# Splitting the four gate chunks of a weight on ScalarE and VectorE instead of ScalarE and GpSimd, in a fused transformer layer on one core

## The chip, the core and the metric

One NeuronCore of a Trainium2 chip runs the whole program. Its engines run side by side, each through its own list of instructions in order: TensorE (PE: matmuls, with its weight loads as PEld), ScalarE (ACT), VectorE (DVE), GpSimd (POOL) and SyncE (SP, which here only issues DMAs). They wait for each other on semaphores. The metric is the device time of one execution in microseconds (us); the kernel before has a median of 1901.56 us over three runs (1901.25 to 1902.65).

## The reference, cut to what matters

```python
x = L0_attn_x                                        # [8, 512, 512] float32
x = x + layernorm(attention(layernorm(x)))           # 16 heads of 32, latent q and kv, rotary
x = x + layernorm(ffn(layernorm(x)))

def ffn(x):                                          # 512 -> 2048 -> 512
    x = fwht(x * SU_ug) / 64
    x_up   = x @ W_up.T   * (Wscale_ug[:2048] * 64)
    x_gate = x @ W_gate.T * (Wscale_ug[2048:] * 64)
    x = silu(x_gate) * x_up
    x = fwht(x * SU_dp) / 64                         # fwht: Walsh-Hadamard transform of the rows
    return x @ W_down.T * (Wscale_dp * 64)
```

The kernel applies the Hadamard transforms to the three weights once, at the start, so that the feed-forward part of each batch is three plain matrix products.

## The kernel before

**Precision.** Nearly every product runs in float16, with each operand split in two: a high half (the value rounded to float16) and a low half (the value minus the high half, rounded to float16). A product is three matmuls: high by high, high by low, low by high. So nearly each tile that comes out of PE is written twice, once high and once low.

**Batches and lists.** There are eight batches of 512 rows. The order of the work on every engine is written out by hand as a list of steps, in three parts: `FRONT` (the weights and the attention of batch 0, into its feed-forward part), `ORDER` (a loop of one batch's length, run six times, in which the feed-forward part of one batch is mixed with the attention of the next; `@1` and `@-1` in a list name the batch after or before), and `BACK` (the end). A step such as `st.7` stands in the lists of several engines, and each engine's part of it waits for the others by semaphores. No scheduler changes these lists.

**Steps named below.** `smax` computes score tiles whose row maxima VectorE takes (line 1494, into `mx`). `st` computes the score tiles again, transposed; ScalarE takes their exponential into `p_hi` (1179), and a second time in float32 (1185 into `p`, 1190 into `ps`), from which GpSimd (1608) and VectorE (1509) make the low halves `p_lo`. `av` multiplies them with the values (961, 964). `proj` makes the rotary queries and keys. `gate`, `up` (both line 1003) and `down` (1028) are the feed-forward products. `warm` is a matmul on the identity that has no use but to keep PE busy.

**The weights, the place of the change.** Each of the three weights is split into chunks of 128x2048 float32 (1 MB), numbered 0 to 11: 0 to 3 are W_down, 4 to 7 W_up, 8 to 11 W_gate. `raw.k` on SP loads chunk k (line 675). `cut.k` splits it: on ScalarE lines 1082 or 1087 multiply it in place by its scales, and line 1090 rounds the result to the high half; on GpSimd line 1577 subtracts, in four pieces of 128x512, and writes the low half. A gate chunk has a scale for each 512 columns, so its first half is four instructions (1087) and not one (1082). Then PE multiplies or transposes the halves (`dy` 828 for W_down, `ut` 854 for the other two), ScalarE copies them out (1096, 1102) and VectorE (1420) for `dy`, PE applies the other half of the Hadamard transform (`dz`, `uh`, both line 840), and ScalarE (1109, 1120) and VectorE (1425, 1434) split the result (`dzh`, `uhh`, `dzl`, `uhl`). The first `gate.0` waits until all 48 of these are done. How large the scales are follows from the maxima of the raw weights, which VectorE takes (`mx`, line 1241, with `ldx` for its own loads); `dsc` and `fsc` make the scales.

**Rooms.** The chunks 8, 10 and 11 lie in the same room (`x2T`), chunk 9 in a part of `gate_w`; the low halves counted by the semaphore `cut_lo` free a room for the next load: `raw.10` waits for the low half of chunk 8, and `raw.11` for that of chunk 10.

Of the kernel before, what the change touches and what calls it, by code (L numbers as in the profile page):

```python
# [66 lines left out]
        up.11@-1 st.30 st.31 proj.3.1 down.9@-1 av.3.0 st.32 st.33 gate.12@-1 up.12@-1 st.34 gate.13@-1 av.3.1
        st.35 up.13@-1 down.10@-1 st.36 down.11@-1 st.37 st.38 gate.14@-1 up.14@-1 st.39 smax.3.0 av.4.0
        smax.3.1 smax.3.2 smax.3.3 down.12@-1 gate.15@-1 smax.3.4 smax.3.5 c.1@1 smax.3.6 st.40 up.15@-1 av.4.1
        st.41 c.0@1 proj.0.0@1 smax.3.7 smax.3.8 gate.16@-1 up.16@-1 st.42 smax.3.9 smax.3.10 down.13@-1  # L70
        smax.3.11 down.14@-1 smax.3.12 smax.3.13 gate.17@-1 smax.3.14 st.43 smax.3.15 up.17@-1 st.44 st.45
        proj.0.1@1 down.15@-1 gate.18@-1 st.46 st.47 up.18@-1 av.5.0 gate.19@-1 st.48 st.49 av.5.1 st.50
        up.19@-1 proj.1.0@1 gate.20@-1 up.20@-1 smax.0.0@1 smax.0.1@1 down.16@-1 smax.0.2@1 down.17@-1
        smax.0.3@1 st.51 smax.0.4@1 down.18@-1 down.19@-1 st.52 st.53 smax.0.5@1 gate.21@-1 st.54 up.21@-1 st.55
        st.56 av.6.0 gate.22@-1 smax.0.6@1 av.6.1 st.57 up.22@-1 gate.23@-1 smax.0.7@1 down.20@-1 smax.0.8@1
        up.23@-1 smax.0.9@1 smax.0.10@1 down.21@-1 st.58 smax.0.11@1 gate.24@-1 st.59 st.60 up.24@-1 gate.25@-1
        st.61 st.62 up.25@-1 down.22@-1 st.63 proj.1.1@1 av.7.0 smax.0.12@1 gate.26@-1 smax.0.13@1 smax.0.14@1
        up.26@-1 smax.0.15@1 down.23@-1 av.7.1 v.0@1 v.1@1 v.2@1 gate.27@-1 down.24@-1 v.3@1 up.27@-1 down.25@-1
        st.0@1 st.1@1 gate.28@-1 up.28@-1 st.2@1 st.3@1 gate.29@-1 o.0 st.4@1 up.29@-1 smax.1.0@1 down.26@-1
        gate.30@-1 smax.1.1@1 st.5@1 o.1 smax.1.2@1 down.27@-1 up.30@-1 smax.1.3@1 gate.31@-1 smax.1.4@1  # L80
        up.31@-1 st.6@1 st.7@1 o.2 av.0.0@1 proj.2.0@1 smax.1.5@1 down.28@-1 down.29@-1 smax.1.6@1 smax.1.7@1
        o.3 smax.1.8@1 smax.1.9@1 down.30@-1 av.0.1@1 smax.1.10@1 down.31@-1 st.8@1 st.9@1 gate.0 up.0 gate.1
        smax.1.11@1 smax.1.12@1 up.1 gate.2 st.10@1 proj.2.1@1 up.2 st.11@1 gate.3 up.3 smax.1.13@1 smax.1.14@1
        down.0 st.12@1 smax.1.15@1
    """,
    ACT="""
        exp.13 exq.6 tanh.3@-1 exr.6 hid.2@-1 exp.14 norm.0 exp.15 tanh.4@-1 exr.7 hid.3@-1 yl.0@-1 exq.7 tk.2.1
        hid.4@-1 exp.16 exr.8 exp.17 exq.8 exp.18 exr.9 tanh.5@-1 exp.19 exq.9 exp.20 exr.10 yn.2@-1 tanh.6@-1
        exp.21 exq.10 xn.0@1 hid.5@-1 hid.6@-1 tanh.7@-1 exp.22 exp.23 hid.7@-1 exr.11 exq.11 tanh.8@-1 exp.24
        exp.25 exq.12 xn.1@1 norm.1 exr.12 tk.3.0 hid.8@-1 tanh.9@-1 exp.26 exp.27 exq.13 exp.28 hid.9@-1 exr.13  # L90
        exr.14 tanh.10@-1 exp.29 exq.14 xn.2@1 exp.30 exp.31 exr.15 norm.2 exq.15 tanh.11@-1 exp.32 hid.10@-1
        exp.33 exr.16 hid.11@-1 tk.3.1 exq.16 xn.3@1 tanh.12@-1 exp.34 exp.35 exq.17 exr.17 yl.1@-1 tanh.13@-1
        hid.12@-1 exp.36 exr.18 exp.37 exq.18 exp.38 exr.19 exp.39 exq.19 yn.3@-1 norm.3 tanh.14@-1 c.1@1 exp.40
        hid.13@-1 hid.14@-1 exr.20 c.0@1 tanh.15@-1 exp.41 exq.20 norm.4 exp.42 exr.21 tk.0.0@1 tanh.16@-1
        hid.15@-1 exp.43 exq.21 exp.44 exp.45 exq.22 exr.22 tanh.17@-1 exp.46 exp.47 exq.23 exr.23 tk.0.1@1
        exp.48 exp.49 exq.24 hid.16@-1 hid.17@-1 exp.50 tanh.18@-1 exr.24 exr.25 fe.0@-1 tanh.19@-1 fe.1@-1
        hid.18@-1 norm.5 hid.19@-1 tanh.20@-1 exp.51 tk.1.0@1 exq.25 exp.52 exr.26 exp.53 exq.26 exp.54
        hid.20@-1 exp.55 exq.27 exr.27 exp.56 tanh.21@-1 exr.28 exp.57 exq.28 hid.21@-1 tanh.22@-1 tanh.23@-1
        exp.58 exr.29 hid.22@-1 hid.23@-1 exp.59 exq.29 tanh.24@-1 exp.60 norm.6 exr.30 exp.61 exq.30 exp.62
        tanh.25@-1 exp.63 exq.31 hid.24@-1 exr.31 hid.25@-1 v.0@1 v.1@1 v.2@1 tanh.26@-1 v.3@1 tanh.27@-1  # L100
# [1584 lines left out]
```

## Time and profile before

| stage of the profiled execution | us | PE busy | ACT busy | DVE busy | POOL busy |
|---|---|---|---|---|---|
| until the first matmul | 26.84 | 0 | 3.69 | 18.52 | 7.75 |
| until the first `dy` (W_down in halves) | 58.41 | 45.57 | 40.98 | 48.66 | 38.89 |
| until 200 us | 114.75 | 107.24 | 88.20 | 94.44 | 51.13 |
| 200 to 285 us: the gate chunks | 85.00 | 74.98 | 84.56 | 56.03 | 48.23 |
| until `gate.0` of batch 0 | 48.37 | 47.82 | 36.05 | 28.01 | 20.77 |
| the loop, into batch 7 | 1424.83 | 1424.71 | 847.53 | 968.65 | 736.97 |
| the end, until the last matmul | 131.00 | 130.94 | 34.04 | 36.57 | 36.68 |
| after the last matmul | 9.30 | 0 | 1.55 | 2.31 | 3.62 |

The span of the profiled execution, from its first to its last instruction, is 1898.5 us; its own time is 1900.29 us, 1.8 us more. The median of the runs shown, 1901.56 us, lies 1.27 us above that. A stage is to be read by the engine whose busy time comes near its length. Times in the trace are from the start of the span.

### The profile page before, as it was taken

What the parts mean: (1) busy time and instruction counts of PE and PEld (TensorE: products, weight loads), DVE (VectorE), ACT (ScalarE), POOL (GpSimd) and SP (SyncE); (2) the same over time, 40 slices, a digit from 0 to 9 for tenths busy, and PEclk for the clock granted to TensorE, in tenths of its full rate; (3) what the DMA queues carried; (4) which work ended last, traced back from release to release, by engine and by line L of the source; (5) the groups of instructions that cost most, each with busy time, mean ns of one, the idle gap of its engine ahead of it and who ended that gap; (6) DMA issues with size and microseconds to landing.
All of it is one profiled execution on the core that took longest, in us unless ns stands there. A gap on an engine that the chain in (4) does not pass through costs nothing.

```text
span 1898.5 us, 46307 instructions
## 1 busy us (share of the span) xinstructions
PE 1831.3 (96%) x18248; PEld 1286.3 (68%) x18248; DVE 1253.2 (66%) x2669; ACT 1136.6 (60%) x2003; POOL 944.0 (50%) x1026
## 2 busy tenths in 40 slices
PE   3799899999999999999999999999999999999998
PEld 1466455777677766777677776777677767776775
DVE  7897665777567765766577766766676766664232
ACT  4668997566556554666566654666466656664222
POOL 3635654455356445555465445545455536444332
PEclk9899999999999999999999999999999999999999
DMA  8856432463355423653455334642455335332332
GB/s 238 253 156 146 129 71 50 116 134 74 84 143 124 98 73 95 146 112 79 96 145 119 100 68 127 138 94 64 116 136 127 79 80 144 91 84 79 106 95 84
DMA packets 351960, 213.16 MB, mean 112 GB/s; under 512 B 284160, under 2 KB 285440, under 8 KB 350720
## 3 DMA queue, kind: packets, MB, share of 16 engines
q1 hardware_dynamic: 343536, 198.72, 43.5%
q10 hardware_dynamic: 8208, 11.48, 1.9%
q8 instruction: 146, 2.39, 0.5%
q14 instruction: 70, 0.57, 0.1%
HBM read 122.06 MB, written 20.98 MB: 75 GB/s over the span
## 4 chain that ended last, share of the span: by engine, by line
PE 88%; ACT 4%; POOL 2%; DVE 2%; issue 2%; DMA 2%; SPq 0%; POOLq 0%; ACTq 0%; DVEq 0%
PE ps L1003 36%; PE ps L1028 18%; PE ps L950 6%; PE ps L939 5%; PE ps L961 5%; PE ps L929 5%; PE ps L995 4%; PE ps L964 3%; PE ps L840 2%; PE ps L898 2%; POOL up_w L1577 1%; PE ps L828 1%; PE ps L908 1%; ACT p_hi L1179 1%; PE ps L921 1%
## 5 line engine op out<-in xcount | busy, mean ns | idle before, releaser
L1179 ACT ACTIVATE p_hi<-ps,exp_scale 128x512 f16<-128x512 f32 x512 | 344.3, 690 | 247.4 <-PE ps L950 247.0
L1494 DVE TENSOR_REDUCE mx<-ps 128x1 f32<-128x512 f32 x512 | 335.9, 686 | 152.3 <-PE ps L939 149.4
L1608 POOL TENSOR_TENSOR p_lo<-p,p_hi 128x512 f16<-128x512 f32 x256 | 296.5, 1158 | 274.7 <-ACT p L1185 223.8
L1003 PE MATMUL ps<-x2T,gate_w 128*128 128x256 f16 x3072 | 377.4, 273 | 0.0
L1003 PE MATMUL ps<-x2T,up_w 128*128 128x256 f16 x3072 | 377.3, 273 | 0.0
L1028 PE MATMUL ps<-room 128*128 128x512 f16 x1536 | 367.7, 379 | 0.0
L1003 PEld LDWEIGHTS ps<-x2T,gate_w 128*128 128x128 f16 x3072 | 298.4, 98 | 58.8 <-issue 4.0
L1003 PEld LDWEIGHTS ps<-x2T,up_w 128*128 128x128 f16 x3072 | 299.2, 98 | 50.2 <-issue 1.9
L1636 POOL TENSOR_TENSOR room<-room 128x256 f16<-128x256 f32 x256 | 172.2, 676 | 300.3 <-ACT room L1215 298.7
L1509 DVE TENSOR_TENSOR p_lo<-ps,p_hi 128x512 f16<-128x512 f32 x256 | 173.8, 687 | 171.3 <-ACT ps L1190 138.9
L1028 PEld LDWEIGHTS ps<-room 128*128 128x128 f16 x1536 | 148.6, 97 | 155.3 <-POOL room L1636 1.0
L1210 ACT ACTIVATE room<-ps,half_gate 128x256 f32<-128x256 f32 x256 | 121.9, 477 | 120.7 <-PE ps L1003 117.7
L1540 DVE SCALAR_TENSOR_TENSOR room<-room,ps 128x256 f32<-128x256 f32 x256 | 106.3, 415 | 129.4 <-ACT room L1210 129.0
L1215 ACT ACTIVATE room<-room 128x256 f16<-128x256 f32 x256 | 104.8, 417 | 145.1 <-PE ps L1028 117.2
L939 PE MATMUL ps<-kT,qT 96*128 96x512 f16 x512 | 171.3, 387 | 9.7 <-DMA qT<-tok 4.5
L1185 ACT ACTIVATE p<-ps,exp_scale 128x512 f32<-128x512 f32 x256 | 177.7, 694 | 1.2 <-POOL p_lo L1608 0.9
L950 PE MATMUL ps<-qT,kT 128*128 128x256 f16 x1024 | 171.6, 273 | 5.6 <-DVE mx L1494 1.8
L1190 ACT ACTIVATE ps<-ps,exp_scale 128x512 f32<-128x512 f32 x256 | 169.2, 668 | 2.1
L950 PEld LDWEIGHTS ps<-qT,kT 128*128 128x128 f16 x1024 | 93.6, 98 | 59.0 <-issue 11.3
L1581 POOL TENSOR_TENSOR rs<-ve,mhalf 128x1 f32<-128x1 f32 x128 | 69.8, 552 | 102.6 <-DVE ve L1446 93.0
L1514 DVE RECIPROCAL nsc<-ps 128x256 f32<-128x256 f32 x64 | 112.1, 1751 | 5.6 <-POOL oT L1614 3.1
L1542 DVE SCALAR_TENSOR_TENSOR room<-ps,room 128x256 f32<-128x256 f32 x256 | 108.7, 424 | 8.8
(197 smaller groups left out, 2527.7 us busy)
## 6 DMA issues: line engine op xcount, KB each, us to landing
room<-down_mid SPq DMA_DIRECT2D x256, 256.0 KB, 3.0
xr<-in_x SPq DMA_DIRECT2D x34, 256.0 KB, 3.6
y_mid<-xr SPq DMA_DIRECT2D x32, 256.0 KB, 2.5
room<-y_mid ACTq DMA_DIRECT2D x32, 256.0 KB, 3.2
xa<-in_x SPq DMA_DIRECT2D x30, 256.0 KB, 3.0
out<-room SPq DMA_DIRECT2D x24, 256.0 KB, 2.1
x2T<-in_W_gate SPq DMA_DIRECT2D x5, 1024.0 KB, 5.4
gate_w<-in_W_down SPq DMA_DIRECT2D x4, 1024.0 KB, 5.9
```

The costliest lines, as they stand in the source:

```text
L939: nc.tensor.matmul(work[k], qT[0:STACK, g % 2, t, h, :], kT[0:STACK, g % 2, :, h, :], start=True, stop=True).then_inc(sm_filled.sem, 1)
L950: mm = nc.tensor.matmul(work[k][:, hh * HALF:(hh + 1) * HALF], kT[:, g % 2, kt, 2 * j + hh, :], qT[:, g % 2, 2 * qh:2 * qh + 2, 2 * j + hh ...
L1003: mm = nc.tensor.matmul(ffn_ps[i % 2][:, half * HALF:(half + 1) * HALF], weights[:, chunks[j // 4], kt, pw, j % 4 * P:(j % 4 + 1) * P], x2 ...
L1028: mm = nc.tensor.matmul(down_ps[t], hid[:, i % 2, ph, t * P:(t + 1) * P], wr[:, i % WB, pw, :], start=j == n == 0, stop=j == NJ - 1 and n ...
L1179: nc.scalar.activation(hi_buf(b, U)[:, 2 * j:2 * j + 2, :].rearrange("p h q -> p (h q)"), work[k], ACT.Exp, scale=exp_scale[:, 0:1]).then_ ...
L1185: nc.scalar.activation(p32[:], work[k], ACT.Exp, scale=exp_scale[:, 0:1]).then_inc(p_right.sem, 1)
L1190: nc.scalar.activation(work[k], work[k], ACT.Exp, scale=exp_scale[:, 0:1]).then_inc(p_left.sem, 1)
L1210: nc.scalar.activation(act[:, i % 2, :], ffn_ps[i % 2][:, 0:HALF], ACT.Tanh, scale=half_gate[:, 0:1]).then_inc(tanh_done.sem, 1)
L1494: nc.vector.tensor_reduce(mx[:, t, h:h + 1], work[k], AX.X, ALU.max).then_inc(sm_freed.sem, 1)
L1509: nc.vector.tensor_tensor(lo, work[k], hi, ALU.subtract).then_inc(st_freed.sem, 1)
L1608: nc.gpsimd.tensor_tensor(lo, p32[:], hi, ALU.subtract).then_inc(p_low.sem, 1)
L1636: nc.gpsimd.tensor_tensor(hid[:, i % 2, 1, :], act[:, i % 2, :], hid[:, i % 2, 0, :], ALU.subtract).then_inc(h_lo.sem, 1)
```

## The change

Chunks 0 to 7 are split as before. For the gate chunks 8 to 11, a constant `FUSED = 8` switches ScalarE to four instructions that read the raw rows, multiply by the scales and write the float16 high half at once (line 1088 of the changed kernel); the second pass of line 1090 is gone for them, and so is the wait for the first pass. VectorE makes the low half, in four instructions that multiply the raw rows by the same scales and subtract the high half (a new step `cut` in its lists, line 1433 there). GpSimd has no part in these four chunks any more. All the lists of all engines are written anew.

```diff
@@ ScalarE, cut_ @@
-                    ins = nc.scalar.activation(raw[k], raw[k], ACT.Copy, scale=factor)
+                    ins = nc.scalar.activation(raw[k] if k < FUSED else cut[k][:, 0, :], raw[k], ACT.Copy, scale=factor)
                 else:
                     for j in range(4):
                         cols = slice(j * 512, (j + 1) * 512)
                         n = 4 * (k - 8) + j
-                        ins = nc.scalar.activation(raw[k][:, cols], raw[k][:, cols], ACT.Copy, scale=small["gscale"][:, n:n + 1])
+                        dst = raw[k] if k < FUSED else cut[k][:, 0, :]
+                        ins = nc.scalar.activation(dst[:, cols], raw[k][:, cols], ACT.Copy, scale=small["gscale"][:, n:n + 1])
+                if k >= FUSED:
+                    ins.then_inc(cut_hi, 1)
+                    return
                 ins.then_inc(r_scaled, 1)
@@ VectorE, new @@
+            def cut_(b, k):
+                dve.wait_ge(cut_hi, k + 1)
+                if k == FUSED > 0:
+                    dve.wait_ge(cut_lo, k)
...
+                    for j in range(4):
+                        cols = slice(j * 512, (j + 1) * 512)
+                        n = 4 * (k - 8) + j
+                        ins = stt(out=cut[k][:, 1, cols], in0=raw[k][:, cols], scalar=small["gscale"][:, n:n + 1],
+                                  in1=cut[k][:, 0, cols], op0=ALU.mult, op1=ALU.subtract)
+                    ins.then_inc(cut_lo, 1)
@@ the lists: one line of FRONT for GpSimd before, one for VectorE now @@
-        low.26 low.27 norm.5 cut.9 cut.10 tok.1.0@1 low.28 low.29 low.30 norm.6 proj.1.1@1 low.31 norm.7
...
+        proj.0.1@1 low.22 low.23 uhl.5 uhl.6 norm.5 low.24 low.25 uhl.7 uhl.8 cut.8 uhl.9 proj.1.0@1 low.26
```

In ScalarE's list, chunk 8 of the kernel before stands between the work on the score tiles (`p_hi`, `p`, `ps`) and a W_up half (`up_w`); `x2T` is the raw chunk, `room` its scales:

```order
L1179 ACTIVATE p_hi<-ps,exp_scale 128x512
L1185 ACTIVATE p<-ps,exp_scale 128x512
L1120 ACTIVATE up_w<-ps,room 128x512
L1087 ACTIVATE x2T<-x2T,room 128x512 x4
L1090 ACTIVATE gate_w<-x2T 128x2048
L1120 ACTIVATE up_w<-ps,room 128x512
L1179 ACTIVATE p_hi<-ps,exp_scale 128x512 x3
```

The same place in ScalarE's list of the changed kernel:

```order
L1189 ACTIVATE p<-ps,exp_scale 128x512
L1194 ACTIVATE ps<-ps,exp_scale 128x512
L1124 ACTIVATE up_w<-ps,room 128x512
L1088 ACTIVATE gate_w<-x2T,room 128x512 x4
L1183 ACTIVATE p_hi<-ps,exp_scale 128x512 x3
L1194 ACTIVATE ps<-ps,exp_scale 128x512 x2
L1124 ACTIVATE up_w<-ps,room 128x512
```

The 2048-wide row is gone, and the four rows of 512 write `gate_w` (the high half) and no longer `x2T`.

In VectorE's list, the place behind the row maxima of the next batch's first group, before:

```order
L1494 TENSOR_REDUCE mx<-ps 128x1 x7
L1500 TENSOR_SCALAR tok<-mx 128x16
L1501 SCALAR_TENSOR_TENSOR tok<-mx,tok 128x16
L1434 SCALAR_TENSOR_TENSOR gate_w<-ps,room,gate_w 128x512
L1509 TENSOR_TENSOR p_lo<-ps,p_hi 128x512
```

And now:

```order
L1514 TENSOR_REDUCE mx<-ps 128x1 x5
L1520 TENSOR_SCALAR tok<-mx 128x16
L1521 SCALAR_TENSOR_TENSOR tok<-mx,tok 128x16
L1433 SCALAR_TENSOR_TENSOR gate_w<-x2T,room,gate_w 128x512 x4
L1529 TENSOR_TENSOR p_lo<-ps,p_hi 128x512
L1454 SCALAR_TENSOR_TENSOR gate_w<-ps,room,gate_w 128x512 x2
```

The low half of chunk 10 has come in as four rows, behind the maxima and ahead of a low half of the score tiles.

In SP's list, the loads of the chunks 10 and 11 (`x2T<-in_W_gate`) among the transposes of queries and keys of the next batch, before:

```order
L675 DMA x2T<-in_W_gate 128x4x512
L745 DMA_TRANSPOSE qT<-tok 128x16x128
L675 DMA x2T<-in_W_gate 128x4x512
L745 DMA_TRANSPOSE qT<-tok 128x16x128
L745 DMA_TRANSPOSE kT<-tok 128x16x128
```

And now:

```order
L675 DMA x2T<-in_W_gate 128x4x512
L745 DMA_TRANSPOSE qT<-tok 128x16x128 x2
L745 DMA_TRANSPOSE kT<-tok 128x16x128
L745 DMA_TRANSPOSE qT<-tok 128x16x128
L675 DMA x2T<-in_W_gate 128x4x512
```

The load of chunk 11 has moved behind three more transposes, two of them those of the next batch's second group.

## Rows read from the trace of the kernel before

**Rows 1.** Busy time by stage; columns as named, then granted clock and DMA.
```profile
core 0: us, PE busy (x) PEld busy (x) DVE busy (x) ACT busy (x) POOL busy (x), PEclk, DMA share, GB/s
85.25:200.00 114.75, 107.24 (x1317) 74.86 (x1318) 94.44 (x178) 88.20 (x134) 51.13 (x48) 0.99 0.65 163
200.00:285.00 85.00, 74.98 (x787) 41.82 (x786) 56.03 (x94) 84.56 (x120) 48.23 (x44) 1.00 0.34 86
285.00:333.37 48.37, 47.82 (x382) 26.26 (x381) 28.01 (x57) 36.05 (x54) 20.77 (x21) 1.00 0.23 56
333.37:1758.20 1424.83, 1424.71 (x14537) 1026.56 (x14536) 968.65 (x2083) 847.53 (x1569) 736.97 (x811) 1.00 0.45 105
...
1889.20:1898.50 9.30, 0.00 (x0) 0.00 (x0) 2.31 (x10) 1.55 (x2) 3.62 (x4) 0.62 0.15 56
```

**Rows 2.** What PE waited for from 200 to 285: total us, times, longest.
```profile
PE ps L950 <- DVE mx L1494: 1.8, 5, 0.9
PE ps L950 <- DVE p_lo L1509: 1.3, 3, 0.8
...
PE ps L854 <- POOL gate_w L1577: 1.1, 1, 1.1
...
PE ps L950 <- DVE rb L1485: 0.2, 1, 0.2
PE ps L939 <- DVE mx L1494: 0.2, 1, 0.2
```

**Rows 3.** Timeline of ScalarE at chunk 8: start, us, instructions, count.
```profile
227.64 0.74 ACT L1120 ACTIVATE up_w<-ps,room 128x512 f16<-128x512 f32 x1
228.21 2.61 ACT L1087 ACTIVATE x2T<-x2T,room 128x512 f32<-128x512 f32 x4
230.86 1.91 ACT L1090 ACTIVATE gate_w<-x2T 128x2048 f16<-128x2048 f32 x1
232.67 0.67 ACT L1120 ACTIVATE up_w<-ps,room 128x512 f16<-128x512 f32 x1
```

**Rows 4.** Low halves on GpSimd: duration ns min/median/max, first and last start.
```profile
L1577 POOL TENSOR_TENSOR gate_w<-x2T,gate_w x8: 1146/1154/1157, 232.8 to 267.8; 128x512 f16<-128x512 f32 x8
```

**Rows 5.** VectorE with two inputs in SBUF, same columns; then GpSimd's timeline there.
```profile
L1338 DVE SCALAR_TENSOR_TENSOR bias_qk<-p_hi,scale,bias_qk x1: 1315/1315/1315, 44.6 to 44.6; 1x512 f16<-1x512 f32 x1
L1338 DVE SCALAR_TENSOR_TENSOR bias_o<-p_hi,v,bias_o x1: 743/743/743, 56.3 to 56.3; 1x512 f16<-1x512 f32 x1
...
L1501 DVE SCALAR_TENSOR_TENSOR tok<-mx,tok x32: 229/231/1193, 85.3 to 1688.1; 128x16 f16<-128x16 f32 x32
...
42.93 2.43 POOL L1571 TENSOR_TENSOR att_w<-gate_w,att_w 128x512 f16<-128x512 f32 x2 [3.76 <-ACT att_w L1054]
```

**Rows 6.** Timelines at GpSimd's first low halves: start, us; idle before in brackets.
```profile
63.47 1.91 ACT L1090 ACTIVATE up_w<-gate_w 128x2048 f16<-128x2048 f32 x1
64.98 1.27 POOL L1596 TENSOR_TENSOR ra<-ra,rb 128x512 f32<-128x512 f32 x1 [1.43 <-DVE rb L1485]
66.21 8.96 POOL L1577 TENSOR_TENSOR up_w<-gate_w,up_w 128x512 f16<-128x512 f32 x8
85.25 3.21 PE L828 MATMUL ps<-ident,up_w 128*128 128x128 f16 x32 [2.06 <-POOL up_w L1577]
```

**Rows 7.** Timeline of VectorE, 47 to 60 us.
```profile
47.20 2.29 DVE L1241 TENSOR_REDUCE room<-x2T 128x1 f32<-128x2048 f32 x1
...
55.18 0.69 DVE L1443 BATCH_NORM_STATS2 st<-xa 128x6 f32<-128x512 f32 x1 [3.06 <-DMA xa<-in_x]
59.01 0.68 DVE L1383 TENSOR_REDUCE room<-ot 128x3 f32<-128x384 f32 x1 [0.24 <-DMA ot<-max_mid]
```

**Rows 8.** SP's queue in 237 to 292 us, and such loads' median to landing.
```profile
268.96 0.38 SPq L675 DMA_DIRECT2D x2T<-in_W_gate  x1
291.41 1.98 SPq L745 DMA_TRANSPOSE qT<-tok  x1
...
x2T<-in_W_gate SPq DMA_DIRECT2D x5, 1024.0 KB, 5.4
```

More of the change, by code:

```diff
@@ L67 @@
[L67 to L76, printed above, removed]
@@ L190 @@
+        smax.1.11@1 smax.1.12@1 gate.2 proj.2.1@1 st.10@1 st.11@1 up.2 gate.3 up.3 smax.1.13@1 smax.1.14@1
+        down.0 st.12@1 smax.1.15@1 st.13@1 gate.4 up.4 st.14@1 st.15@1 down.1 down.2 av.1.0@1 st.16@1 st.17@1
+        st.18@1 av.1.1@1 gate.5 up.5 st.19@1 st.20@1
     """,
     ACT="""
[L192 to L193 removed]
@@ new lines @@
+        exp.22 exp.23 dyh.12 exq.11 exr.11 xn.2@1 norm.1 dzh.7 dzh.8 dyh.13 exp.24 exr.12 exp.25 exq.12 tk.3.0
+        exp.26 dyh.14 exr.13 exp.27 exq.13 exp.28 dzh.9 exr.14 dzh.10 xn.3@1 dyh.15 exp.29 exq.14 dzh.11 ue.0
+        cut.5 ue.1 exp.30 c.1@1 exr.15 norm.2 ue.2 exp.31 exq.15 dzh.12 exp.32 exp.33 exr.16 exq.16 dzh.13
+        tk.3.1 exp.34 ue.3 exr.17 exp.35 exq.17 exp.36 dzh.14 exr.18 exp.37 exq.18 ue.4 c.0@1 cut.6 ue.5 dzh.15
+        uhh.0 exp.38 exp.39 exq.19 norm.3 tk.0.0@1 ue.6 exr.19 uhh.1 exp.40 exp.41 exq.20 exr.20 ue.7 uhh.2
@@ new lines @@
+        cut.7 exp.42 norm.4 exr.21 ue.8 uhh.3 uhh.4 ue.9 exp.43 exq.21 ue.10 exp.44 exp.45 exq.22 ue.11 exr.22
+        uhh.5 exp.46 exp.47 exq.23 exr.23 uhh.6 cut.8 exp.48 exp.49 exp.50 exr.24 exr.25 uhh.7 ue.12 uhh.8
+        exp.51 ue.13 exq.24 tk.0.1@1 uhh.9 norm.5 exq.25 exp.52 ue.14 exr.26 exp.53 exq.26 uhh.10 ue.15 exp.54
+        exp.55 exr.27 ue.16 exq.27 cut.9 uhh.11 uhh.12 ue.17 tk.1.0@1 exp.56 ue.18 exr.28 uhh.13 exp.57 exq.28
+        uhh.14 cut.10 uhh.15 ue.19 exp.58 exp.59 exr.29 exq.29 exp.60 uhh.16 exr.30 ue.20 uhh.17 exp.61 exq.30
@@ new lines @@
+        ue.21 ue.22 exp.62 ue.23 norm.6 exp.63 exq.31 exr.31 uhh.18 uhh.19 ue.24 v.0@1 v.1@1 tk.1.1@1 norm.7
+        exp.0@1 exp.1@1 exr.0@1 exq.0@1 uhh.20 exp.2@1 exp.3@1 uhh.21 exq.1@1 exr.1@1 ue.25 exp.4@1 exr.2@1
+        uhh.22 ue.26 oe.0 uhh.23 cut.11 ue.27 v.2@1 v.3@1 uhh.24 uhh.25 ue.28 oe.1 ue.29 exp.5@1 exq.2@1 exp.6@1
+        exp.7@1 exq.3@1 ue.30 uhh.26 exr.3@1 uhh.27 ue.31 yn.0 oe.2 uhh.28 uhh.29 exp.8@1 yn.1 exp.9@1 exr.4@1
+        uhh.30 exq.4@1 tk.2.0@1 uhh.31 tanh.0 oe.3 hid.0 tanh.1 exp.10@1 exp.11@1 hid.1 exr.5@1 tanh.2 exq.5@1
@@ L1415, in fsc @@
                 link(ts(eps_f[:], small["f_own"][:, 1:2], small["f_own"][:, 1:2], EPS, ALU.mult, ALU.mult))
+            def cut_(b, k):
+                dve.wait_ge(cut_hi, k + 1)
+                if k == FUSED > 0:
+                    dve.wait_ge(cut_lo, k)
+                if k < 8:
+                    factor = small["dscale"][:, k:k + 1] if k < 4 else small["rscale"][:, 0:1]
+                    stt(out=cut[k][:, 1, :], in0=raw[k], scalar=factor, in1=cut[k][:, 0, :],
+                        op0=ALU.mult, op1=ALU.subtract).then_inc(cut_lo, 1)
+                else:
+                    for j in range(4):
[4 more added lines that the diff above has]
+                    ins.then_inc(cut_lo, 1)
             def dyl(b, n):
```

464 lines of the change are left out of this document (228 added, 236 removed).

## The prediction

> **What bounds the kernel now.** I read the busy times by stage first, since PE's 96% over the whole span hides that its limits differ. In the loop, which is three quarters of the span, PE is busy for 1424.71 of 1424.83 us [rows 1]: there PE's own work sets the time, and an engine that gets less to do gives nothing. Behind the last matmul lie 9.30 us that the change doesn't touch. So a gain can only come from ahead of `gate.0` of batch 0, at 333.37 us. The same PE steps stand ahead of `gate.0` in both kernels' lists, only mixed otherwise; what counts is how long PE stands idle among them.
>
> That idle time lies mostly in two stages. From 85.25 to 200 us PE lacks 7.5 us (114.75 less 107.24), from 200 to 285 us it lacks 10.0 (85.00 less 74.98), from 285 to `gate.0` only 0.55 [rows 1]. In the middle one, ScalarE is busy for 84.56 of 85.00 us, VectorE for 56.03, GpSimd for 48.23 [rows 1]. ScalarE is the bound there, and this is the stage in which the gate chunks are cut. The view of PE's waits in this stage [rows 2] tells what ended the idle time: eleven groups, 8.9 us in all. Of these, VectorE's row maxima and its rotary part are 1.8, 0.2 and 0.2, GpSimd's cut of an earlier W_up chunk (a `gate_w` row, but chunk 6) is 1.1, and the rest are results of ScalarE or low halves that follow a second exponential on ScalarE.
>
> **What goes from ScalarE.** A gate chunk holds ScalarE from 228.21, the start of its four scalings, to 232.67, when the next step starts: 4.46 us [rows 3]. The new form is four instructions of 512 columns that read the same float32 and write float16. The trace has both halves of that, apart: four 512-wide scalings, and a float16 rounding. The scalings take 2.61 us from first start to last end, and the half of line 1120 ahead of them started 0.57 before the first; four at that spacing are 2.28. I take 2.3, bounds 2.28 and 2.65 (the start of line 1090 less the start of 1087, the wait between the two passes with it). So a chunk gives back 2.16 us, four give 8.6; with the upper bound 1.81 each, 7.2. Since ScalarE is full there, it comes earlier by that much from one step to the next, and PE, which waits on it, could gain as much.
>
> **What is late next.** PE has 10.0 us to gain there. Of that, 2.2 (VectorE's maxima and rotary part) and 1.1 (GpSimd's chunk 6, which stays as it is) do not hang on ScalarE [rows 2]. They remain: 10.0 less 3.3 is 6.7. That is below the 8.6 that ScalarE gives, so 6.7 is the term. It is 0 at the least if other waits take the place, and at the most the whole 10.0.
>
> **What comes to VectorE.** Sixteen instructions of 128x512 with two inputs in SBUF. The nearest row by form is that of `bias_o`, two SBUF inputs, 512 columns, if on one partition: 743 ns. But its twin for `bias_qk` took 1315 [rows 5]. It started at 44.6, while GpSimd worked from 42.93 to 45.36, whereas that of `bias_o` had GpSimd nearly to itself; and the small instruction of line 1501, which reads two SBUF tensors as well, takes 231 ns as a rule and 1193 once [rows 5]. So such an instruction waits for most of what is left of a GpSimd instruction that has begun: 0.57 of 0.77 us in the first case, up to 0.96 of one that lasts 1.155. That is 0.743 each without meeting one, 11.9 in all, and at most 16 times 0.96 more, 15.4. GpSimd, without its gate pieces, is busy for about 45% of the stage (48.23 less three chunks of 4.6, of 78); at that share, with 0.4 as the mean wait of one that meets it, the estimate is 0.18 each and 2.9 in all. I take 14.8, nearer to the free price, since most meet nothing. PE's waits on VectorE in this stage are 3.5 us (1.8, 1.3, 0.2, 0.2) with 56.03 us of work on it [rows 1, 2]; 14.8 more at that rate are 0.9 more. I take 0.9 off the gain: 5.8. For chunk 10 the four rows come ahead of a low half of the score tiles, which an `av` of PE waits for: 3 us, hidden if PE's work ahead of that `av` covers it, and the bound of this term if not.
>
> The Trainium skill, "GPSIMD Engine Reference", section "Key points", says that GpSimd shares its SBUF interfaces with VectorE and contends with VectorE instructions that have two SBUF inputs; the 1315 beside the 743 agrees. By the rule alone, with no price for a meeting, one would have to take the change for a bad one.
>
> **What goes from GpSimd.** Sixteen pieces of 1.155 us [rows 4], 18.5 us. GpSimd is not the bound there, so I give it nothing. But its low halves of the score tiles no longer stand behind a chunk, which is a bit of the waits already counted.
>
> **The early part.** All lists are new, so the part ahead of 200 us can shift too. PE's first `dy`, at 85.25, waits for GpSimd's first sixteen pieces, which start at 66.21 behind a rotary sum of 1.27; ScalarE's high half was there at 65.38 [rows 6]. Now the pieces of three chunks stand ahead of that sum, then the sum, then the last chunk: the start can come 0.8 earlier, the sum counts 1.27 among them, but a low half of the keys (1.1, as one such piece [rows 4]) has gone behind: 65.4 and sixteen pieces (17.9) and 1.25 give 84.6. Against this, the scales that all this waits for may come later. On ScalarE two more pairs of weight halves stand ahead of the first latent, four instructions at the 0.65 of one scaling (2.61 by four, [rows 3]), 2.6 us; on VectorE one more maximum of a chunk, 2.29, stands ahead of `dsc`; there, 3.06 and 0.24 us of idle time can take it up, and a statistics row of 0.69 has gone behind [rows 7]. 4.9 less 3.3 less 0.7 is 0.9 later. Together 85.5: I take 0 for the early part, with -1.7 (no delay at all, and the sum of maxima of the small transfer sooner) and +2 as bounds.
>
> **The late load.** The load of chunk 11 now stands behind the next batch's transposes; the last of these was issued at 291.41 and takes 1.98 to issue, the load was issued at 268.96 before, and takes 5.4 to land [rows 8]. On the new clock that is 291.4 less 5.8, then 2.0, 0.4 and 5.4: 293.4. The list has moved chunk 11's cut on ScalarE behind ten more halves and exponentials as well, and from 285 on ScalarE has 12.3 us to spare of 48.37 [rows 1]. So I count 0; the bound is one landing, 5.4, if ScalarE stands waiting for it and everything queued behind its `cut.11` (`ue.27`, the values' high halves, `uhh.24`) makes PE wait.
>
> **The sum.** Own time of the profiled execution 1900.29 (span 1898.5 and 1.8 around it), less 6.7, plus 0.9, early part 0, late load 0: 1894.5. The median of the runs shown lies 1.27 higher: 1895.8.
>
> **Rivals.** (1) *The relief goes into other waits.* ScalarE's list runs ahead, but PE's steps there form chains: a result goes from PE to ScalarE to VectorE and back through one PSUM bank, and the length of such a chain doesn't shrink when ScalarE is less full. For it: only 3.7 us of the 8.9 are waits on ScalarE itself; VectorE's part, 3.5 with its low halves, grows with its new work. Against it: ScalarE's 99.5%. At a gain of 1 to 3 us the time is about 1899.5. (2) *VectorE becomes the bound, by meeting GpSimd.* If every new instruction meets one, VectorE has 56.03, 11.9 and 15.4, or 83.3 us, in a stage that should last 79: the stage shortens by 1.7 at the most, and as VectorE also waits for PE and ScalarE there, hardly at all: 1900 to 1902. For it: 1315 beside 743, and that the list puts each chunk's four one behind the other, so that one delay moves three more. Against it: only one of 32 of line 1501 reached 1.19, and GpSimd is idle half the time. The rule of the Trainium skill named above is this rival's. (3) *Slower: the loop loses its tightness.* All lists of the loop are new as well. It had 0.12 us of idle PE in 1424.83. A wait of w in the new loop comes back six times. From w = 1.0 us it eats the 5.8; from 1.6 the kernel is slower by over 0.2%; at 2.0 it is 1907.8. For it: the fifth of its eight `av` now follows directly on its last score tile, where a row-maximum product lay between. Against it: that `av` starts on tiles that are older, and the spare time of the other engines in the loop is large (ScalarE 847.53, VectorE 968.65 of 1424.83). (4) *The change gives more than this*, because GpSimd's release takes the 1.1 and VectorE's list is better mixed: the whole 10.0, 1891.6.
>
> **How the numbers follow.** A change below 0.2%, 3.8 us, can't be told from none here. The forecast, a gain of 3.8 to 9 us, gets 0.58; rival 4 gets 0.06; rival 1 gets 0.17; rival 2 gets 0.08; rival 3 gets 0.11, of which 0.02 within 0.2%. That makes faster 0.64, same 0.27, slower 0.09. The range of 8 in 10 takes in the forecast with its bounds (all of the 10.0 and 1.7 early: 1889.9) and the rivals 1 and 2 up to 1902: 1890.0 to 1902.0, leaving out most of rival 3 and the edges.
>
> **What would show it.** In the changed profile, a gate chunk on ScalarE lasts about 2.3 us with no 2048-wide row behind it; VectorE's new rows are near 0.74 us, some up to 1.7 beside GpSimd; no cut of a gate chunk on GpSimd. The first `dy` starts at 85 give or take 2; `gate.0` starts at about 327.6; in the stage of the gate chunks, PE's idle time is near 4.2 us, and ScalarE still nearly full. The loop has no idle PE, and each of its turns takes as long as before. It is wrong if `gate.0` comes at 331 or later, or if the loop's stage is longer than 1424.8 and some tenths.

## The result: slower by 0.26%, and the profile after

Over 20 runs the changed kernel has a median of 1906.71 us (1902.64 to 1912.85), the kernel before, over 20 runs beside them, 1902.36. The ratio, taken from all the runs and not from the two medians, is 1.0026, with a 95% interval of 1.0020 to 1.0033. The forecast was a gain of 5.8 us; the median moved 4.35 us the other way. The profiled execution of the changed kernel took 1902.68 us, near the fastest of its runs, 2.4 us more than that of before.

The busy times by stage, in the columns of [rows 1], show that the forecast gain is there, and that it is lost again:

```profile
85.25:200.00 114.75, 105.83 (x1308) 73.76 (x1308) 96.40 (x174) 88.61 (x135) 53.34 (x50) 0.98 0.67 159
200.00:285.00 85.00, 80.58 (x843) 46.77 (x840) 67.62 (x112) 82.05 (x124) 37.96 (x34) 1.00 0.37 75
285.00:327.00 42.00, 41.98 (x343) 23.41 (x343) 29.29 (x59) 31.36 (x48) 15.87 (x16) 1.00 0.33 91
327.00:1760.50 1433.50, 1425.53 (x14535) 1024.89 (x14533) 981.34 (x2083) 851.78 (x1569) 732.45 (x811) 1.00 0.46 105
```

In the stage of the gate chunks PE stands idle for 4.42 us (85.00 less 80.58) where it was 10.0, and the first matmul of `gate.0` comes at 326.57 instead of 333.21: 6.6 us earlier. From 85.25 to 200 us PE lacks 8.92 us, where it lacked 7.51; the sum had 0 for that. Of the waits of [rows 2], in the same view and columns, these lead now:

```profile
PE ps L939 <- DVE mx L1514: 1.0, 2, 0.6
PE ps L950 <- DVE p_lo L1529: 0.8, 1, 0.8
PE ps L854 <- POOL gate_w L1597: 0.5, 1, 0.5
```

But in the loop PE lacks 7.97 us (1433.50 less 1425.53), where it lacked 0.12. TensorE's clock has no part in that: the granted clock in the loop's row is 1.00, the level of 2.4 GHz, in both traces. The view of PE's waits in the loop (total us, times, longest) names what it waits for:

```profile
PE ps L950 <- DMA qT<-tok: 6.2, 6, 1.4
PE ps L939 <- DMA qT<-tok: 1.7, 2, 0.9
```

The 6.2 us are six waits, one in nearly each turn, always at the same step, `st.16`. It needs the queries of the second group, transposed once more with their row maxima in them (`stq.1`). The timeline of the second turn shows the way there: VectorE writes the maxima into `tok` (first fence), SP issues (second), and PE waits (third).

```profile
549.06 0.62 DVE L1521 SCALAR_TENSOR_TENSOR tok<-mx,tok 128x16 f16<-128x16 f32 x1
```

```profile
549.37 0.48 SPq L762 DMA_DIRECT2D y_mid<-xr  x1
551.39 0.32 SPq L701 DMA_DIRECT2D room<-down_mid  x1
551.76 0.91 SPq L710 DMA_DIRECT2D xa<-in_x  x2
552.79 3.35 SPq L745 DMA_TRANSPOSE qT<-tok  x1
```

```profile
559.65 0.60 PE L950 MATMUL ps<-qT,kT 128*128 128x256 f16 x4 [1.09 <-DMA qT<-tok]
```

The maxima are ready at 549.7. SP stands at a weight load (`wl.4`, line 701), which has to wait until `down.0` is done, then issues two loads of the next batch's rows (`xl.0`, `xl.1`, line 710), and only then the transpose: 3.1 us behind the maxima. The DMA view gives its time from issue to landing (last number):

```profile
qT<-tok SPq DMA_TRANSPOSE x1, 6.7
```

In the kernel before, the same places of the second turn read:

```profile
557.55 0.23 DVE L1501 SCALAR_TENSOR_TENSOR tok<-mx,tok 128x16 f16<-128x16 f32 x1
```

```profile
556.14 0.32 SPq L701 DMA_DIRECT2D room<-down_mid  x1
557.88 2.09 SPq L745 DMA_TRANSPOSE qT<-tok  x1
560.02 1.03 SPq L710 DMA_DIRECT2D xa<-in_x  x1
```

```profile
565.31 0.38 PE L950 MATMUL ps<-qT,kT 128*128 128x256 f16 x2
```

```profile
qT<-tok SPq DMA_TRANSPOSE x1, 5.2
```

There the transpose is issued 0.1 us behind the maxima, lands in 5.2 us, and PE comes to `st.16` 2.2 us after that (565.31 less 557.88 less 5.2).

The two turns can be laid over each other at their `up.0`, before (first fence) and now (second):

```profile
543.29 1.47 PE L1003 MATMUL ps<-x2T,up_w 128*128 128x256 f16 x12
```

```profile
537.67 1.47 PE L1003 MATMUL ps<-x2T,up_w 128*128 128x256 f16 x12
```

From there, the issue comes 0.5 us later (15.1 after 14.6), as the new lists have the maxima ready earlier in the turn (12.0 us after `up.0` instead of 14.5); the landing takes 1.5 longer (6.7 after 5.2); and PE wants `st.16` 1.1 earlier (at 20.9, its start less its wait, after 22.0). Together 3.1 us against a cover of 2.2: a wait of about 1 us.

### The profile page after: what moved, and what is told of

Its sections match the earlier page's. It is cut to its first block, busy times and chain, and to the rows that moved or that the text cites. A ratio compares the mean times of both kernels' runs of the same rounds, so it can differ in the third digit from the quotient of the medians.

```text
span 1900.8 us, 46304 instructions
## 1 busy us (share of the span) xinstructions
PE 1833.0 (96%) x18248; PEld 1286.2 (68%) x18248; DVE 1279.3 (67%) x2685; ACT 1132.4 (60%) x1999; POOL 924.3 (49%) x1010
## 4 chain that ended last, share of the span: by engine, by line
PE 86%; ACT 4%; DMA 4%; DVE 2%; issue 1%; SPq 1%; POOL 1%; POOLq 0%; ACTq 0%; DVEq 0%
PE ps L1003 34%; PE ps L1028 17%; PE ps L939 6%; PE ps L950 6%; PE ps L929 5%; PE ps L995 4%; PE ps L961 4%; DMA qT<-tok 3%; PE ps L964 2%; PE ps L840 2%; PE ps L898 2%; PE ps L828 1%; PE ps L908 1%; ACT p_hi L1183 1%; DMA xa<-in_x 1%
## 5 line engine op out<-in xcount | busy, mean ns | idle before, releaser
L1616 POOL TENSOR_TENSOR ra<-ra,rb 128x512 f32<-128x512 f32 x64 | 81.6, 1274 | 77.9 <-DVE rb L1505 60.2
```

## Experiments

A turn is the time from one `up.0` to the next; "waits for qT" are PE's from the first `gate.0` to 1760 or 1770 us. Where the turns 2 to 6 are all near 208.34, the wait stands outside them: in the first turn with all transposes given room, in the seventh in the others. The medians are over 4 to 20 runs. Ratios are to the kernel before on the same chip, from all runs of both.

| kernel | first `gate.0` | turns 2 to 6 | waits for qT | median us | ratio, 95% interval |
|---|---|---|---|---|---|
| before | 333.21 | 208.34 | 0 | 1902.36 | |
| changed | 326.57 | 209.28 to 210.72 | 8.0 | 1906.71 | 1.0026 (1.0020 to 1.0033) |
| changed, second trace | 325.83 | 209.83 to 210.76 | 11.4 | 1906.89 | 1.0031 (1.0019 to 1.0043) |
| `stq.1` ahead of the loads | 327.85 | 208.45 to 209.73 | 4.4 | 1899.45 | 0.9986 (0.9977 to 0.9994) |
| and `wl.4`, `tok.0.1` | 325.78 | 208.85 to 209.90 | 0.8 | 1900.52 | 0.9985 (0.9977 to 0.9994) |
| all transposes given room | 324.76 | 208.33 | 0.4 | 1893.01 | 0.9961 (0.9948 to 0.9975) |
| PE's `down.2` ahead | 327.20 | 208.72 to 209.55 | 4.9 | 1904.35 | 1.0017 (1.0006 to 1.0028) |
| before, with the two moves | 333.33 | 208.34 to 212.23 | 8.6 | 1907.89 | 1.0039 (1.0026 to 1.0053) |
| orders alone | 337.98 | 209.28 to 211.30 | 9.6 | 1916.14 | 1.0072 (1.0059 to 1.0084) |
| split alone | 338.48 | 208.34 | 1.0 | 1908.03 | 1.0031 (1.0019 to 1.0043) |
| split alone, later places | 341.77 | 208.34 | 0.7 | 1910.17 | 1.0048 (1.0034 to 1.0061) |
| ScalarE's part alone | 330.42 | 208.34 to 208.71 | 1.3 | 1899.46 | 0.9989 (0.9980 to 0.9998) |
| VectorE's part alone | 340.94 | 208.34 | 0.9 | 1910.12 | 1.0046 (1.0032 to 1.0060) |
| room, less on VectorE | 326.74 | 208.33 | 0 | 1893.95 | 0.9960 (0.9947 to 0.9974) |

### The loop: is it SP's queue?

**`stq.1` ahead of the two loads**, in SP's list of the loop:

```diff
-        xl.0@1 xl.1@1 stq.1 stk.2.0 stk.2.1
+        stq.1 xl.0@1 xl.1@1 stk.2.0 stk.2.1
```

> The changed kernel with one step moved in SP's list of the loop: the transpose stq.1 goes ahead of the two loads xl.0 and xl.1 of the next batch's rows. Theory A (SP's queue): in the changed kernel VectorE has the row maxima for stq.1 ready at 549.7 us of the second turn, but SP issues it at 552.79, behind wl.4 (which waits for down.0) and these two loads, and it lands at 559.65 with 512 KB of loads ahead of it; st.16 waits 1.1 to 1.4 us in each turn. Then the wait at st.16 falls under 0.5 us in each turn, the loop's idle PE from 8.0 to 2 us or less, and the median from 1906.7 to 1897 to 1902. Theory B (PE's own new order, or another engine, sets the loop): the wait stays or moves to the next step, the median is 1905 to 1908.

The median fell to 1899.45, below that of before. SP's timeline of the second turn:

```profile
553.60 0.32 SPq L701 DMA_DIRECT2D room<-down_mid  x1
554.04 2.94 SPq L745 DMA_TRANSPOSE qT<-tok  x1
557.02 1.06 SPq L710 DMA_DIRECT2D xa<-in_x  x2
```

```profile
qT<-tok SPq DMA_TRANSPOSE x1, 4.6
```

Issue came 0.9 us earlier in the turn, and the landing took 4.6 us instead of 6.7: the two loads had cost 3 us together, most of it behind the issue. The waits at `st.16` went from 6.2 us in six to 1.0 in one. That one wait is in the seventh turn, whose list (`BACK`) is unchanged; in turns 2 to 6 there is none. Theory A held for this step, but not to the end: with 3.4 us at other steps, PE's waits are still over 4 us, more than the 2 expected.

```profile
PE ps L939 <- DMA qT<-tok: 3.4, 3, 1.8
PE ps L950 <- DMA qT<-tok: 1.0, 1, 1.0
```

**Ahead of `wl.4` too, and `tok.0.1` earlier on GpSimd.**

`wl.4` crosses the border of the loop, from the end of SP's list to its start (and so from the end of `FRONT` and into `BACK`, which the diff leaves out).

```diff
@@ SP @@
-        xl.0@1 xl.1@1 stq.1 stk.2.0 stk.2.1
...
-        fe.2@-1 wl.3 fe.3@-1 oe.3 wl.4
+        stq.1 wl.4@-1 xl.0@1 xl.1@1 stk.2.0 stk.2.1
...
+        fe.2@-1 wl.3 fe.3@-1 oe.3
@@ GpSimd @@
-        low.22 fs.0@-1 hid.16@-1 fs.1@-1 low.23 norm.4 tok.0.1@1
+        low.22 fs.0@-1 fs.1@-1 tok.0.1@1 hid.16@-1 low.23 norm.4
```

> As the first, and stq.1 goes ahead of wl.4 as well (wl.4 is moved over the border of the loop, behind stq.1), and on GpSimd tok.0.1 (the rotary rows behind the transpose that smax.0.0 waits for) goes ahead of a hidden half, a low half and a norm. Theory A: both places at which PE waits in the loop (st.16 6.2 us in six turns, smax.0.0 1.7 in two) are gone, each turn lasts 208.34 as in the kernel before, and the median is 1894 to 1897, what the forecast gave. Theory B: each turn lasts 209.3 or more, and the median is 1904 or more.

The waits for qT were down to 0.8 us, but the turns stayed at 208.85 or more, and the median, 1900.52, missed the 1894 to 1897. The second move had made a wait of its own: `low.23` now stood behind `tok.0.1` on GpSimd, and an `av` waited for it in each turn, 0.3 us of the 0.5 by which these turns are longer than 208.34; the rest isn't shown.

```profile
PE ps L961 <- POOL p_lo L1628: 1.6, 6, 0.3
PE ps L939 <- DMA qT<-tok: 0.8, 2, 0.6
```

**Every late transpose given room.** As the last, with `tok.0.1` behind `low.23`, and three more places of SP's list:

```diff
-        ln1.2@1 wl.13@-1 stk.3.0 stk.3.1
+        ln1.2@1 stk.3.0 stk.3.1 wl.13@-1
-        wl.17@-1 wl.18@-1 stk.0.1@1 rl.0
+        wl.17@-1 stk.0.1@1 wl.18@-1 rl.0
-        rl.1 wl.29@-1 stk.1.1@1
+        rl.1 stk.1.1@1 wl.29@-1
```

> The changed kernel with every late transpose of queries and keys in the loop given room in SP's queue: stq.1 ahead of wl.4, xl.0 and xl.1; stk.3.0 and stk.3.1 ahead of wl.13; stk.0.1 ahead of wl.18; stk.1.1 ahead of wl.29; and on GpSimd tok.0.1 behind low.23, ahead of hid.16 and norm.4. Theory A (only the transposes make the new loop wait): the waits of PE for qT in the loop, 7.9 us in the changed kernel, are 1 us or less in all, each turn is 208.4 to 208.7 us, and the median is 1893 to 1897. Theory B (the new lists wait in other places too, which come out when these are gone): turns of 209 us or more, and a median of 1899 or more.

Theory A, fully: five turns of 208.33, one wait left, in the first turn, and a median of 1893.01; by the ratio 0.39% faster than before. The view of PE's waits in the loop, whole:

```profile
PE ps L938 <- DMA qT<-tok: 0.4, 1, 0.4
```

This kernel beats both. It differs from the changed one only in where five transposes on SP and two steps on GpSimd (`tok.0.1` and `hid.16`) stand in the lists, so these places cost some 13 us: 13.7 between 1906.71 and 1893.01, 12.8 with the medians of before on the two chips, 1902.36 and 1901.49, taken off.

**PE's side.** The new list of PE also asks for `st.16` earlier: `down.2` has gone behind it.

```diff
-        gate.5 st.16@1 st.17@1 down.2 av.1.1@1
+        gate.5 down.2 st.16@1 st.17@1 av.1.1@1
```

> The changed kernel with one step moved in PE's list of the loop: down.2 (1.3 us) goes ahead of st.16 and st.17, as in the kernel before; SP's list stays. Theory A: st.16 comes 1.3 us later in the turn and its wait of 0.9 to 1.5 us falls under 0.4, the loop's idle PE from 8.0 to 3 us or less, and the median from 1906.7 to 1898 to 1903. Theory B (PE's order has no part in it): the wait moves with the step, and the median is 1905 or more.

Half of it held. In turns 2 to 6 the wait at `st.16` is gone but for 0.4 us once; in its place a smaller wait came at a later score step, for a low half of VectorE (2.3 us in the five turns from the third on). The first turn took 213.55 with waits of its own, and the median of 1904.35 is above the range given.

```profile
PE ps L949 <- DMA qT<-tok: 2.8, 2, 2.4
PE ps L949 <- DVE p_lo L1528: 2.3, 5, 0.5
PE ps L938 <- DMA qT<-tok: 2.1, 2, 1.2
```

**The same wait made in the kernel before**, by two moves and none else:

```diff
@@ SP @@
-        xl.0@1 wl.3@-1 rl.3@-1 wl.4@-1 stq.1 xl.1@1 stk.2.0
+        wl.3@-1 rl.3@-1 wl.4@-1 xl.0@1 xl.1@1 stq.1 stk.2.0
@@ PE @@
-        gate.5@-1 down.2@-1 st.16 st.17 av.1.1
+        gate.5@-1 st.16 st.17 down.2@-1 av.1.1
```

> The kernel before with two moves that the new lists of the loop make, and no other: on SP the loads xl.0 and xl.1 right ahead of stq.1 (they stood before wl.3 and behind stq.1), on PE down.2 behind st.16 and st.17 (it stood ahead of them). Theory A: stq.1 is issued at the same time of the turn, 13.4 us behind up.0, lands in 6.3 to 7 us instead of 4.6 to 5.4, and st.16 wants it 1.3 us earlier, at 19.5: PE waits 0.3 to 1.0 us in each turn, the turn becomes 208.7 to 209.4, the median 2 to 6 us above that of before, and gate.0 stays at 333. Theory B: the loop stays at 208.34 and the median within 1.5 us of before.

The loop that had no wait got 8.6 us of them, all at this step, and the median rose to 1907.89. Issue stayed at 14.6 us behind `up.0` in both kernels (not 13.4, as the expectation has it); the landing took 8.4 us in the second turn, and between 5.3 and 8.4 in the five, against the 6.3 to 7 expected. So the waits were longer than foreseen in four of the turns, and absent in one.

```profile
556.63 0.91 SPq L710 DMA_DIRECT2D xa<-in_x  x2
558.00 4.06 SPq L745 DMA_TRANSPOSE qT<-tok  x1
```

```profile
566.58 0.60 PE L950 MATMUL ps<-qT,kT 128*128 128x256 f16 x4 [2.28 <-DMA qT<-tok]
```

**The changed kernel again**, unchanged.

> The changed kernel as it is, for a second trace and for times on the chip of the three others. Theory A: gate.0 at 326 to 328, waits for qT in the loop of 6 us or more in all, at st.16 in most turns and at the first row maxima of a group in some; the time of the execution goes with the sum of these waits (1902.7 with 7.9 us of them in the first trace), so a slower one shows more of them and nothing else. Theory B: a slower execution has the same waits and is longer elsewhere.

```profile
PE ps L950 <- DMA qT<-tok: 8.3, 7, 1.6
PE ps L939 <- DMA qT<-tok: 3.1, 3, 1.3
```

This execution took 1905.45 us, 2.77 more than the first. Its waits for qT are 3.4 us longer (11.4 less 8.0) and its `gate.0` is 0.74 earlier: 2.7. So in these two traces the difference between executions of this kernel is that of the waits and of the start; the spread of its runs, 10 us against 4.5 for those of before and 3.8 for the five with all transposes given room, is in keeping with it.

### Ahead of the loop: the split or the order?

**The orders alone**: `FUSED = 12` in the changed kernel, no `cut` on VectorE, and GpSimd's four steps put back where the high halves are ready (the diff shows one of the four).

```diff
-        FUSED = 8
+        FUSED = 12
@@ GpSimd, FRONT @@
-        norm.4 low.24 tok.0.1@1
+        norm.4 cut.8 low.24 tok.0.1@1
```

> The changed kernel's lists with the old split: ScalarE in two passes, GpSimd makes the low halves of chunks 8 to 11 (put into its list where their high halves are ready), no cut on VectorE. Theory F (the new split itself gives the gain ahead of gate.0): gate.0 comes 5 to 7 us later than in the changed kernel, at 332 to 334 us, and the median is 5 to 7 us above its 1906.7, 1912 to 1914. Theory O (the new order gives it): gate.0 stays at 327 to 329, and the median within 2 us of 1906.7. Either way the loop waits as in the changed kernel, some 8 us or more in six turns.

Theory F, and by more than it said: `gate.0` at 337.98, 11.4 us later than with the new split, and 4.8 later than before, with GpSimd's steps at the places chosen here.

**The split alone**: all lists of before, only GpSimd's four steps gone and VectorE's four in.

```diff
@@ VectorE, FRONT @@
-        uhl.4 low.23 uhl.5
+        uhl.4 low.23 cut.8 uhl.5
-        low.27 smax.0.0@1
+        low.27 cut.9 smax.0.0@1
-        smax.0.7@1 uhl.13
+        smax.0.7@1 cut.10 uhl.13
-        uhl.18 norm.7
+        uhl.18 norm.7 cut.11
```

> The lists of the kernel before with the new split: ScalarE writes the high halves of chunks 8 to 11 at once, VectorE makes their low halves at the place in its old list where the high half is ready, GpSimd has none of them. Theory F (the split itself gives the gain): gate.0 at 327 to 329, each turn of the loop 208.34, and the median 5 to 6.5 us below that of before, 1896 to 1897. Theory O (the order gives the gain): gate.0 at 331 or later, and the median within 2 us of that of before.

Neither theory: `gate.0` came at 338.48, 5.3 us later than before. ScalarE is no longer full, and PE is busy for less than the 74.98 of before:

```profile
200.00:285.00 85.00, 72.05 (x737) 40.99 (x739) 61.42 (x104) 75.66 (x112) 33.66 (x31) 0.98 0.29 80
```

The timelines of VectorE and PE at chunk 9 show one of the places. The four new rows stand ahead of the row maxima, and PE can't write the next score tile until they are taken:

```profile
255.25 3.36 DVE L1433 SCALAR_TENSOR_TENSOR room<-gate_w,room 128x512 f16<-128x512 f32 x4
258.53 2.67 DVE L1514 TENSOR_REDUCE mx<-ps 128x1 f32<-128x512 f32 x4
```

```profile
259.27 0.39 PE L939 MATMUL ps<-kT,qT 96*128 96x512 f16 x1 [2.76 <-DVE mx L1514]
```

**The split alone, at later places**: the same lists, with each `cut` behind the step that precedes it in the changed kernel.

```diff
@@ VectorE, FRONT @@
-        uhl.8 uhl.9
+        uhl.8 cut.8 uhl.9
-        uhl.12 low.28
+        uhl.12 cut.9 low.28
-        mtok.0@1 uhl.17
+        mtok.0@1 cut.10 uhl.17
-        smax.1.2@1 ys.0
+        smax.1.2@1 cut.11 ys.0
```

> The lists of the kernel before with the new split, as in the run of the split alone, but VectorE's four cuts later, at the neighbours that they have in the changed kernel: cut.8 behind uhl.8, cut.9 behind uhl.12, cut.10 behind mtok.0, cut.11 behind smax.1.2. Theory P (the loss of the split alone came from the places that were chosen on VectorE, ahead of row maxima and low halves for which PE waits): gate.0 at 327 to 331 instead of 338.5, median 1896 to 1900. Theory I (split and order need each other: the old lists of PE and ScalarE can't use the time that ScalarE gets back): gate.0 at 333 or later, median 1902 or more.

Worse, 341.77: theory I so far as these two sets of places go. Other places in the old lists weren't tried.

**ScalarE's part alone and VectorE's part alone**, in the lists of before. For VectorE's part the places are those of the split alone, and the scale in its instruction is 1.

The first is the code of the changed kernel with every list of before, unedited, and `cut` on no list of VectorE. The second is the split alone with this edit:

```diff
-        FUSED = 8
+        FUSED = 12
@@ VectorE, cut_ @@
-                        ins = stt(out=cut[k][:, 1, cols], in0=raw[k][:, cols], scalar=small["gscale"][:, n:n + 1],
+                        ins = stt(out=cut[k][:, 1, cols], in0=raw[k][:, cols], scalar=1.0,
```

> The lists of the kernel before, all of them, and only ScalarE's part of the change: four instructions write the high half of a gate chunk at once, GpSimd makes the low halves at its old places with its old instructions (it subtracts from rows that are no longer scaled, so the low halves of these four chunks have wrong values), VectorE has nothing new. Theory R (what ScalarE gives back reaches PE in the old order, as the sum had it): gate.0 at 326 to 329 us, 4 to 7 us earlier than before, and the median 1895 to 1898. Theory I (the old order of PE can't use it): gate.0 within 1.5 us of 333.3, and the median within 2 us of before.

> The lists of the kernel before with ScalarE's two passes as they were, and only VectorE's part: the sixteen rows of low halves on VectorE at the places of the run of the split alone, none on GpSimd. By the forecast's price (0.9 us for 14.8 us more on VectorE) gate.0 comes at 333 to 335. Theory V (the rows stand on VectorE ahead of row maxima and low halves for which PE waits, and each four cost PE 2 to 3 us): gate.0 at 339 to 346, and the median 1908 to 1915.

ScalarE's part alone brings `gate.0` forward by 2.8 us, to 330.42, between the two theories; VectorE's part alone (which takes GpSimd's sixteen pieces away too, and whose rows took 0.68 us instead of 0.74) puts it back by 7.7, to 340.94, theory V. Together that is +4.9, and the split alone measured +5.3: in the old order the two parts add up. The waits of PE with VectorE's part alone lead with VectorE's own results:

```profile
PE ps L840 <- DVE up_w L1454: 3.6, 2, 1.9
PE ps L939 <- DVE mx L1514: 2.9, 3, 2.5
```

**Less on VectorE in the new order**, in the kernel whose transposes have room:

```diff
                     for j in range(4):
+                        if j == 0:
+                            dve.memset(cut[k][:, 1, :3 * 512], 0.0)
+                        if j < 3:
+                            continue
```

> The kernel with the room in SP's queue (median 1893.0, gate.0 at 324.76), with VectorE's part of the gate chunks cut down: of the four rows of a chunk three are one write of zeros, so three quarters of these low halves are left out of the computation. VectorE has some 7 us less ahead of gate.0. By the forecast's price (0.9 for 14.8) it is 0.3 to 0.6 us faster, 1892.0 to 1893.0. If VectorE's rows delay PE in the new lists as in the old ones, gate.0 comes 2 us or more earlier, and the median is 1891 or less.

The median, 1893.95, isn't lower than 1893.01, and the first `gate.0` (326.74) lies within the 324.76 to 327.85 that the six other traces of the new order and split show. The write of zeros took 0.70 us, so VectorE had 5.2 us less, not 7. PE's waits from 200 us to `gate.0` are the same in kind and size, among them:

```profile
PE ps L938 <- DVE mx L1517: 1.0, 2, 0.6
PE ps L949 <- DVE p_lo L1532: 0.8, 1, 0.8
```

So in the new order VectorE's new rows have no price that can be seen here. The intervals of the two ratios, 0.9961 and 0.9960, leave room for some 2 us, and a quarter of the rows was still there.

## Where the prediction was right and where it failed

**The step that failed** is the one on the loop. The sum counted nothing for it: it took the loop to have no idle PE and each turn to take as long as before, though all lists of the loop were new. The loop has 8 to 11 us of idle PE, and the six turns are 8.4 us longer, which is the second of the prediction's own signs of being wrong. The cover that it lost is the 2.2 us between the landing of `stq.1` and `st.16`. The text on the order followed the load of chunk 11 in SP's list, but not the loop's own transposes past the loads that were moved ahead of them. The sum of the profiled execution with that term: 1900.29, less 6.6 for `gate.0`, plus 8.4 that the six turns from the first `up.0` to the last but one are longer (1258.9 less 1250.5), plus 0.5 behind them, is 1902.6, and 1902.68 was measured.

**Rival 3** had the mechanism, a wait that comes back in each turn, and nearly the size: it put w at 1.6 us for a loss of over 0.2%, and the turns are 1.4 longer on average (8.4 by 6). It had the wrong place, `av.4`, where the traces of the changed kernel show no wait, and a small chance, 0.11. Its argument against itself, that ScalarE and VectorE have time to spare in the loop, is true and doesn't touch a DMA queue.

**The bound.** That the stage from 200 to 285 us was ScalarE's, that PE's idle time would fall to about 4.2 and that `gate.0` would come near 327.6 is what the profile shows: 4.42 and 326.57. (The 327.6 counts from 333.37, the border of a stage; `gate.0` itself started at 333.21 before.) ScalarE's timeline at the chunks 8 and 11 (as [rows 3]), the start of chunk 11 before, and VectorE's new rows (ns min/median/max, as [rows 5]):

```profile
229.69 2.70 ACT L1088 ACTIVATE gate_w<-x2T,room 128x512 f16<-128x512 f32 x4
232.14 1.98 ACT L1183 ACTIVATE p_hi<-ps,exp_scale 128x512 f16<-128x512 f32 x3
293.30 2.57 ACT L1088 ACTIVATE room<-x2T,room 128x512 f16<-128x512 f32 x4
```

```profile
281.61 2.56 ACT L1087 ACTIVATE x2T<-x2T,room 128x512 f32<-128x512 f32 x4
```

```profile
L1433 DVE SCALAR_TENSOR_TENSOR gate_w<-x2T,room,gate_w x8: 741/742/1647, 238.1 to 276.8; 128x512 f16<-128x512 f32 x8
L1433 DVE SCALAR_TENSOR_TENSOR room<-gate_w,room x4: 742/742/743, 254.6 to 256.6; 128x512 f16<-128x512 f32 x4
L1433 DVE SCALAR_TENSOR_TENSOR room<-x2T,room x4: 747/747/752, 295.9 to 297.9; 128x512 f16<-128x512 f32 x4
```

**Its working was only half right.** It took the gain as a property of the split: 6.7 for PE from ScalarE's relief, 0.9 lost on VectorE. The relief itself was near: a chunk holds ScalarE for 2.45 us (the next step at chunk 8 starts at 232.14), not 2.3, where [rows 3] had 4.46, so four give back 8.0. In the old order the relief is worth 2.8 and VectorE's rows cost 7.7; in the new order the rows cost nothing visible, and the orders without the split cost 4.8. The 6.6 us are the two together. And the order took something from ScalarE in this stage as well: chunk 11 is now cut at 293.30, behind its end, and was cut at 281.61. So that 4.42 and 326.57 lie so near to the forecast is in part luck. The mean rate of waits per busy time, from which the 0.9 came, says nothing on four rows in a line ahead of a step for which PE waits; where they stand sets their price. Rival 1, relief that goes into other waits, is what the old order does with 5.2 of the 8.0 us.

**Small terms.** VectorE's row was priced at 0.743 us and took 0.742; one of sixteen met GpSimd and took 1.647, where 2.9 us of meetings were expected in all. The Trainium skill, "GPSIMD Engine Reference", section "Key points", names that contention; here it is 0.9 us, and taken by itself it would have called the change a bad one, and for another reason than the one measured. The first `dy` came at 86.58, within 85 give or take 2. The load of chunk 11 ([rows 8]) was issued at 285.55 and landed 6.5 us later, at 292.1, where the sum had 293.4, and cost nothing: from 285 us on PE lacks 0.02 us.

**The range** of 1890 to 1902 left the measured 1906.71 out. With the transposes given room, the rest of the sum comes out near: 1893.01, on another chip, is 2.8 us below the forecast, and its `gate.0`, 324.76, is 2.8 us ahead of 327.6.

## What to carry to other kernels

When a change rewrites the lists of a loop, go through each wait of the engine that bounds it, and for each DMA on which it rests work out issue, landing and need in one turn: a loop without idle time tells nothing of how thin its margins are, and here 2.2 us were the whole of it. A load that may come late should not stand ahead of a transpose that is wanted soon, neither in the list of the issuing engine, where a wait of the load holds up all that follows, nor just before it among the transfers. And price work that goes to an engine with spare time by what stands behind it in its list, not by the engine's share of busy time.

## What was not expected of the hardware

Two loads of 256 KB issued 1.0 us ahead of a transpose lengthen its way from issue to landing: it takes 6.3 to 7.0 us in turns 2 to 6 of the changed kernel, and 4.3 to 4.6 in those turns with `stq.1` ahead of the loads. In the kernel before with the two moves, where they are issued 1.4 us ahead, it takes between 5.3 and 8.4. Its issue on SP isn't constant either: 2.09 us in the kernel before, 2.94 with `stq.1` ahead of the loads, 3.35 in the changed kernel, 4.06 with the two moves. The Trainium skill, "Trainium Kernel Development and Optimization", section "Key Constraints", says that DMAs of all queues run on the same 16 engines and interleave; the longer landing agrees with it. How the time divides between the engines and the queue, and what lengthens the issue, wasn't tried.
